# Image 1 loaded from ScalarE's queue, landmark pooling by TensorE products, skip term made on GpSimd, last scan unit in halves

## The edit

The load of image 1 is issued from ScalarE's queue; the identity table goes to SyncE's queue with 32 more columns, a pooling pattern. The pooled rows are a product of the normalised rows with that pattern, copied by ScalarE, in place of a second transposition and a VectorE reduction. The skip term u * D is made on GpSimd for each image and added by transposing products at the head of the first sum, in place of a diagonal product late in the scan part. The last unit's scan, multiplication by C, sum, gating and output product are done by halves of the 256 inner channels, in separate banks.

```diff
 "PE": """
...
-        drive.4/1 sum.3/0 drive.6/0 sum.2/1 drive.5/1 sum.4/0 sum.5/0 sum.3/1 sum.4/1 drive.6/1 sum.6/0 skip/0
-        sum.5/1 turn_y/0 sum.7/0 skip/1 sum.6/1 out/0 turn_y/1 sum.7/1 g/0 out/1 g/1
+        drive.4/1 sum.3/0 drive.6/0 sum.2/1 drive.5/1 sum.4/0 sum.5/0 sum.3/1 sum.4/1 drive.6/1 sum.6/0
+        sum.5/1 turn_y/0 y.0/0 y.1/0 sum.6/1 out.0/0 out.1/0 turn_y/1 y.0/1 y.1/1 g/0 out.0/1 out.1/1 g/1
     """,
     "ACT": """
-        rstd0/0 rstd0/1 xn/0 landmarks/0 q/0 xn/1 v/0 landmarks/1 K_exp/0 v/1 q/1 N.0/0 N.1/0 NT.0/0 K_exp/1
+        rstd0/0 rstd0/1 pool/0 xn/0 landmarks/0 q/0 pool/1 xn/1 v/0 landmarks/1 K_exp/0 v/1 q/1 N.0/0 N.1/0 NT.0/0 K_exp/1
...
     """,
     "POOL": """
...
-        G.2/1 G.3/1 G.4/0 G.5/0 G.4/1 G.5/1 ffn1/0 diag.1/0 ffn1/1 diag.2/0 scan.0/0 scan.1/0 scan.0/1 scan.2/0
+        G.2/1 G.3/1 G.4/0 G.5/0 G.4/1 G.5/1 ffn1/0 skip/0 diag.1/0 ffn1/1 diag.2/0 scan.0/0 skip/1 scan.1/0 scan.0/1 scan.2/0
...
     """,
     "DVE": """
-        x/0 x/1 xn/0 xn/1 pool/0 landmarks/0 pool/1 K/0 landmarks/1 K_sum/0 N.0/0 N.1/0 K/1 N.0/1 NT.0/0 N.1/1
+        x/0 x/1 xn/0 xn/1 landmarks/0 K/0 landmarks/1 K_sum/0 N.0/0 N.1/0 K/1 N.0/1 NT.0/0 N.1/1
...
-        scan.4/0 scan.3/1 scan.5/0 scan.4/1 scan.6/0 drive.7/0 scan.5/1 scan.7/0 scan.6/1 drive.7/1 scan.7/1
-        gated/0 hc.7/1 out/0 gated/1 ffn2/0 out/1 ffn2/1
+        scan.4/0 scan.3/1 scan.5/0 scan.4/1 scan.6/0 drive.7/0 scan.5/1 last.0/0 last.1/0 scan.6/1 drive.7/1 last.0/1
+        hc.0/1 gated.0/0 gated.1/0 last.1/1 hc.1/1 out/0 gated.0/1 gated.1/1 ffn2/0 out/1 ffn2/1
     """,
...
@@ -103,8 +103,9 @@
     return tab, at
 
 
-TAB, TABW = table_layout(("ident", P), ("qmask", HH), ("kmask", HH),
+TAB, TABW = table_layout(("ident", P), ("pool", NL // TT), ("qmask", HH), ("kmask", HH),
                          ("part1", 1), ("part2", 1), ("pick", NS), ("halfsum", P))
+FIRST = P + NL // TT
 DFT, DFTW = table_layout(("cos", C), ("sin", C), ("nsin", C), ("icos", C), ("insin", C),
                           ("eye_sq", NL), ("eye_cube", NL))
 
@@ -120,6 +121,7 @@
     def put_dft(name, a):
         dft[:, DFT[name][0]:DFT[name][1]] = a
     put("ident", np.eye(P))
+    put("pool", p[:, None] // POOLED == np.arange(NL // TT)[None, :])
     put("halfsum", (p[:, None] // NL == p[None, :] // NL) / YS)
 
     in_half = p[:, None] // HS % HH == np.arange(HH)[None, :]
@@ -206,7 +208,7 @@
         bdt = sb("bdt", [P, DT])
         negA = sb("negA", [P, DT, NS])
         dskip = sb("dskip", [P, DT])
-        ddiag = sb("ddiag", [P, DT, P])
+        skip = each("skip", [P, DT, T])
         wout = sb("wout", [P, DT, C])
         wre = sb("wre", [P, P])
         wim = sb("wim", [P, P])
@@ -357,10 +359,10 @@
 
         @block.sync
         def _(sp):
-            for b in range(B):
-                sp.dma_start(xin[:, b], x[b].rearrange("(t p) c -> p t c", p=P)).then_inc(x_in[b], 16)
+            sp.dma_start(xin[:, 0], x[0].rearrange("(t p) c -> p t c", p=P)).then_inc(x_in[0], 16)
+            sp.dma_start(tb[:, 0:FIRST], tab[:, 0:FIRST]).then_inc(I["ident_in"], 16)
             sp.dma_start(wqkv[:, :], W_attn).then_inc(I["qkv_in"], 16)
-            sp.dma_start(tb[:, P:], tab[:, P:]).then_inc(I["tab_in"], 16)
+            sp.dma_start(tb[:, FIRST:], tab[:, FIRST:]).then_inc(I["tab_in"], 16)
 
             sp.wait_ge(x_in[B - 1], 16)
             for dst, src in ((df[:, :], dft), (wre[:, :], w_re), (wim[:, :], w_im), (wproj[:, :], W_proj),
@@ -426,10 +428,11 @@
                     keep_busy(bank(1, 2), IDLE["xn"][b])
                 pe.wait_ge(S["a_xn_ready"], b + 1)
 
-                for k in range(2):
-                    for t in range(TT):
-                        mm = pe.transpose(bank(b, k)[:, t * P:(t + 1) * P], a_xn[b][:, t, :], ident)
+                for t in range(TT):
+                    mm = pe.matmul(bank(b, 1)[:, t * (NL // TT):(t + 1) * (NL // TT)], a_xn[b][:, t, :], const("pool"),
+                                   start=True, stop=True)
                 mm.then_inc(S["a_xT_ps"], 1)
+                turn(bank(b, 0), a_xn[b], S["a_xT_ps"])
 
             def landmarks(b):
                 pe.wait_ge(I["qkv_in"], 16)
@@ -744,62 +747,68 @@
 
                 if k in POOL_UNITS[b]:
                     pe.wait_ge(E["hc_ready"][b], k + 1)
+
+                def add_turned(a, first, last):
+                    for d in range(DT):
+                        for t in range(TT):
+                            mm = pe.matmul(bank(b, 0)[:, t * DI + d * P:t * DI + (d + 1) * P],
+                                           a[:, d, t * P:(t + 1) * P], ident, is_transpose=True,
+                                           start=(first and d == 0 and t == 0),
+                                           stop=(last and d == DT - 1 and t == TT - 1))
+                    return mm
                 if k == 0:
                     pe.wait_ge(S["duT_ready"], b + 1)
+                    pe.wait_ge(E["G_ready"][b], NITER + 2)
+                    add_turned(skip[b], True, False)
+                for n in range(NQ):
+                    mm = add_turned(hc[b][:, k % 2, :, n, :], False, k == NU - 2 and n == NQ - 1)
+                mm.then_inc(E["sum_ps"][b], 1)
+
+            def y_rows(b, d):
+
+                return bank(b, 1 - d)[:, 0:T]
+
+            def sum_last(b, d):
+
+                if NU - 1 in POOL_UNITS[b]:
+                    pe.wait_ge(E["hc_ready"][b], NU)
+                for n in range(NQ):
+                    if NU - 1 not in POOL_UNITS[b]:
+                        pe.wait_ge(S["last_hc"], NQ * d + n + 1)
+                    mm = pe.matmul(y_rows(b, d), ident, hc[b][:, (NU - 1) % 2, d, n, :], start=False, stop=(n == NQ - 1))
+                mm.then_inc(E["sum_ps"][b], 1)
+
+            def turn_y(b, _):
+
+                pe.wait_ge(S["yT_part_ready"], b + 1)
+                pe.wait_ge(E["dBu_ready"][b], NU)
                 for d in range(DT):
-                    for n in range(NQ):
-                        if k == NU - 1:
-                            if k not in POOL_UNITS[b]:
-                                pe.wait_ge(S["last_hc"], NQ * d + n + 1)
-                            mm = pe.matmul(bank(b, 1)[:, d * T:(d + 1) * T], ident, hc[b][:, k % 2, d, n, :],
-                                           start=False, stop=(d == DT - 1 and n == NQ - 1))
-                            continue
-                        for t in range(TT):
-                            mm = pe.matmul(bank(b, 0)[:, t * DI + d * P:t * DI + (d + 1) * P],
-                                           hc[b][:, k % 2, d, n, t * P:(t + 1) * P], ident, is_transpose=True,
-                                           start=(k == 0 and d == 0 and n == 0 and t == 0),
-                                           stop=(k == NU - 2 and d == DT - 1 and n == NQ - 1 and t == TT - 1))
-                mm.then_inc(E["sum_ps"][b], 1)
-
-            def skip_u(b, _):
-
-                last = [j for j in range(NU) if DRIVEN[b][j] == "D"]
-                if last:
-                    pe.wait_ge(E["dBu_ready"][b], last[-1] + 1)
-                else:
-                    pe.wait_ge(S["bc_hi"], 2 * b + 2)
-                pe.wait_ge(I["wconv_ready"], 1)
-                for d in range(DT):
-                    pe.matmul(bank(b, 1)[:, d * T:(d + 1) * T], ddiag[:, d, :], u[b][:, d, :],
-                              start=(d == 0), stop=False)
-
-            def turn_y(b, _):
-
-                pe.wait_ge(S["yT_part_ready"], b + 1)
+                    for t in range(TT):
+                        pe.matmul(y_rows(b, d)[:, t * P:(t + 1) * P], yT_part[b][:, t, d * P:(d + 1) * P], ident,
+                                  is_transpose=True, start=(t == 0), stop=False)
+
+            def project_out(b, d):
+                if d == 0:
+
+                    pe.wait_ge(E["h_ready"][b], NU)
+                    for t in range(TT):
+                        pe.matmul(bank(b, 2)[:, t * C:(t + 1) * C], x2T[b][:, t * P:(t + 1) * P], ident,
+                                  is_transpose=True, start=(t == 0), stop=False)
+                pe.wait_ge(S["ym_ready"], DT * b + d + 1)
                 for t in range(TT):
-                    for d in range(DT):
-                        pe.matmul(bank(b, 1)[:, d * T + t * P:d * T + (t + 1) * P],
-                                  yT_part[b][:, t, d * P:(d + 1) * P], ident, is_transpose=True,
-                                  start=False, stop=False)
-
-            def project_out(b, _):
-                pe.wait_ge(S["yT_part_ready"], b + 1)
-                for t in range(TT):
-                    pe.matmul(bank(b, 0)[:, t * C:(t + 1) * C], x2T[b][:, t * P:(t + 1) * P], ident, is_transpose=True,
-                              start=(t == 0), stop=False)
-                for d in range(DT):
-                    pe.wait_ge(S["ym_ready"], DT * b + d + 1)
-                    for t in range(TT):
```

(94 more changed lines are left out.)

## The computation

```
x = x + attention(layernorm(x))      # 16 images of 256 x 128; 16 heads, 64 landmarks, iterative inverse (6 steps)
x = x + ffn(layernorm(x))            # real(ifft(fft(x) @ w)) + bias
x = x + mamba(layernorm(x))
x = x + ffn(layernorm(x))

landmarks(t) = t.reshape(B, nh, 64, T // 64, hs).mean(axis=3)        # of q and k

# mamba: 256 inner channels d, 16 states n, T = 256 steps
x_, res = split(x @ W_in);  u = silu(causal_conv4(x_) + conv_b)
delta, Bm, Cm = split(u @ W_x);  delta = softplus(delta @ W_dt + b_dt)
state[d, n] = exp(delta * A) * state + delta * Bm * u                # step by step over T
y[t, d]     = sum_n state[d, n] * Cm[t, n]
y = (y + u * D) * silu(res)                                          # u * D is the skip term
out = y @ W_out
```

## Baseline

| | |
|---|---|
| median of 3 executions | 145.4 us (145.27 to 147.39) |
| the profiled execution: span of its slowest core | 143.9 us |
| spans of the 8 cores in it | 142.9 to 143.9 us |
| granted TensorE clock, cores | 0.996 to 1.000 |

### Profiler output for the unedited kernel

One profiled execution on the slowest core, in us unless ns is written; L12 is line 12 of the kernel. 1 busy time (PEld: TensorE's weight loads), 2 busy tenths in 40 slices (PEclk: granted clock), 3 DMA queues, 4 the chain that ended last, 5 costly groups with the idle time before them and its releaser, 6 DMA issues.

```text
span 143.9 us, 4114 instructions; the slowest of 8 cores (142.9 to 143.9 us)
## 1 busy us (share of the span) xinstructions
PE 130.4 (91%) x1681; PEld 104.3 (72%) x1681; DVE 117.2 (81%) x213; ACT 92.2 (64%) x233; POOL 60.8 (42%) x59
## 2 busy tenths in 40 slices
PE   6689999999999999999889858578999999999991
PEld 2277877869697978795677636456788899999990
DVE  0757998467889897689778999599999999999873
ACT  3244898143647474644379979799999999940301
POOL 8000566114651541300000600606999989997000
PEclk9999999999999999999999999999999999999999
DMA  4798720000000000000000070077625323200011
GB/s 91 115 228 121 107 75 0 5 0 7 5 5 0 5 5 5 5 0 5 0 0 0 12 209 11 5 67 224 145 43 178 68 82 46 100 5 0 0 33 40
DMA packets 8050, 7.37 MB, mean 51 GB/s; under 512 B 2496, under 2 KB 5728, under 8 KB 8032
## 3 DMA queue, kind: packets, MB, share of 16 engines
q1 hardware_dynamic: 7888, 7.05, 22.7%
q10 hardware_dynamic: 144, 0.07, 0.2%
HBM read 6.82 MB, written 0.29 MB: 49 GB/s over the span
## 4 chain that ended last, share of the span: by engine, by line
PE 71%; DVE 18%; ACT 3%; issue 3%; DMA 3%; DVEq 0%; SPq 0%
PE PS L724 11%; PE PS L758 7%; PE PS L544 6%; PE PS L547 4%; DVE arena L1453 3%; PE PS L554 3%; PE PS L595 3%; PE PS L483 3%; PE PS L601 3%; PE PS L493 3%; PE PS L679 3%; DMA xin<-in_L_attn_a_x 3%; PE PS L754 2%; DVE conv L1378 2%; PE PS L415 2%
## 5 line engine op out<-in xcount | busy, mean ns | idle before, releaser
L1176 POOL TENSOR_TENSOR arena<-arena,c_ring 128x1024 f32<-128x1024 f32 x15 | 35.1, 2363 | 15.0 <-DVE arena L1453 14.1
L1453 DVE TENSOR_TENSOR_SCAN arena<-arena,PS 128x1024 f32<-128x1024 f32 x16 | 35.9, 2277 | 0.7 <-PE PS L724 0.6
L1050 ACT ACTIVATE arena<-delta_all,negA 128x255 f32<-128x255 f32 x64 | 26.5, 498 | 0.2 <-DVE arena L1453 0.2
L1149 POOL TENSOR_TENSOR work<-work 128x432 f32<-128x432 f32 (+1 forms) x12 | 11.5, 969 | 26.5 <-DVE work L1286 26.5
L544 PE MATMUL PS<-work 64*64 64x72 f32 x576 | 21.6, 225 | 0.0
L544 PEld LDWEIGHTS PS<-work 64*64 64x64 f32 x576 | 19.3, 133 | 0.1
L724 PE MATMUL PS<-arena 128*128 128x256 f32 x80 | 19.0, 384 | 0.2 <-DVE arena L1453 0.2
L867 ACT ACTIVATE arena<-PS 128x512 f32<-128x512 f32 (+1 forms) x12 | 8.9, 746 | 13.1 <-PE PS L758 6.3
L724 PEld LDWEIGHTS PS<-arena 128*128 128x128 f32 x80 | 14.4, 190 | 3.0 <-issue 1.3
L758 PE MATMUL PS<-tb,arena 128*128 128x128 f32 x112 | 14.1, 273 | 0.2 <-POOL arena L1176 0.2
L758 PEld LDWEIGHTS PS<-tb,arena 128*128 128x128 f32 x112 | 12.8, 141 | 1.3 <-POOL arena L1176 0.4
(11 more groups left out here) (195 smaller groups left out, 275.2 us busy)
## 6 DMA issues: line engine op xcount, KB each, us to landing
c_ring<-c_dram SPq DMA_DIRECT2D x16, 256.0 KB, 4.5
df<-in_dft SPq DMA_DIRECT2D x1, 384.0 KB, 3.5
xin<-in_L_attn_a_x SPq DMA_DIRECT2D x2, 128.0 KB, 3.4
win<-in_L_attn_b_W_in SPq DMA_DIRECT2D x1, 256.0 KB, 6.2
convw_b<-in_L_attn_b_conv_w SPq DMA_DIRECT2D x1, 256.0 KB, 6.1
xT<-in_xT SPq DMA_DIRECT2D x2, 128.0 KB, 2.4
out_x<-m_xn SPq DMA_DIRECT2D x2, 128.0 KB, 1.8
wqkv<-in_L_attn_a_W_attn SPq DMA_DIRECT2D x1, 192.0 KB, 4.2
```

Source lines behind the costliest of these rows:

```text
L1050: ins = act.activation(dA[b][:, k % 2, d, n, 1:T], delta[b][:, d, 1:T], ACT.Exp, scale=negA[:, d, NQ * k + n:NQ * k + n + 1])
L1149: pool.tensor_tensor(Gz[b][:, 0:LINE, c0:ZC], Gz[b][:, 0:LINE, c0:ZC], Sz[b][:, 0:LINE, c0:ZC], ALU.subtract).then_inc(E["G_ready"][b], 1)
L1176: pool.tensor_tensor(hc[b][:, k % 2].rearrange("p d n t -> p d (n t)"), hst[b][:, k % 2].rearrange("p d n t -> p d (n t)"), c_ring[b][:, k ...
L1453: dve.tensor_tensor_scan(flat(hst[b][:, k % 2]), flat(dA[b][:, k % 2]), flat(driven(b)), 0.0, ALU.mult, ALU.add).then_inc(E["h_ready"][b], 1)
```

## Forecast, written ahead of the run

Bound by engines in turn: a dependent chain, TensorE from about 10 us, then TensorE, VectorE and GpSimd tied from 103 us. -0.5 + 0.3 + 0.5 - 0.45 = -0.15, slightly more from halves: 145.1 us against 145.4, range 144.3 to 145.9.

## Measured

Change in run time: +1.4%.

| | before | changed |
|---|---|---|
| median of 4 executions | 145.34 us (145.13 to 147.39) | 147.36 us (146.5 to 148.16) |
| ratio of the times | | 1.0141, 95% interval 1.008 to 1.0202 |
| span of the slowest core, profiled execution | 143.9 us | 144.7 us |
| spans of the 8 cores in it | 142.9 to 143.9 us | 144.0 to 144.7 us |

The kernel became slower. Its four executions took 146.5, 146.6, 148.12 and 148.16 us. In the last two, one or two cores had a span of 146.1 to 146.4 us and a mean granted TensorE clock of 0.988; all other cores stood at 145.0 us or less. So there are two things to explain: a loss that every core has, and TensorE clock that single cores lose.

What follows compares the result with a forecast made beforehand.

Steps and rivals of the forecast that it cites:

- into a gap: Scan stage: the skip product moved to GpSimd falls into a gap there and is free.
- 0.5 us of gain from the start: Start: second load queue removes most of image 1's 0.36 us wait, pooled rows come earlier; 0.5 us gained in all.
- 0.3 us and 0.5 us lost to TensorE's skip transposes: Scan stage, before each image's first sum: four transposes of 0.5 us; image 0 loses 0.3 us, image 1 0.5 us.
- 0.45 us where the skip product stood in front of a sum: Tail: without the four-matmul skip product, the sum after GpSimd's last product starts some 0.45 us earlier.
- nothing from the halves: Tail: halves free output banks sooner, but TensorE's products remain and gating is already hidden; nothing counted.
- a little more from the halves: Final sum: an unsized extra gain from the halves, added to -0.15 us to reach 145.1 us.
- strongest rival: Start gains nothing as loads slow each other, transposes hit the tied chain, split scans add overhead: 146.1 us; no chance given.

## Review

### Why the prediction was wrong

The kernel took 147.36 us where 145.1 us had been forecast, and 145.34 us before. "Mean core span" below is the mean span of the cores that kept TensorE's clock: 143.1 us before, 144.5 us changed. The main cause of the slowdown is the skip term's new way: about 1.45 us, of which only 0.8 us had been counted. GpSimd's two products cost 0.85 us (with them left out of the changed kernel the mean core span fell from 144.5 to 143.7 us; added to the kernel before, with nothing reading them, they took the time up by a factor of 1.0084, interval 1.0034 to 1.0133). The eight skip transposes on TensorE cost 0.6 us (left out: 0.55 us less). Neither is paid back: the earlier load gains some 0.2 us and the end 0.3 us, and the new pooling costs 0.4 us.

- The prediction had the skip product on GpSimd fall "into a gap" and be "free". This is the step that failed: a cost of 0.85 us was put at nothing. GpSimd was idle at both places, but VectorE was not, and it stood still until GpSimd was done: a tensor_scalar (a tile with one number added) of 2 columns went from 0.16 to 1.00 us, a cast from 0.28 to 0.62 us, both ending within 0.15 us of GpSimd's product. On all 8 cores of every profiled execution the stretch from image 0's statistics after the attention to VectorE's product `du` of image 1 took 31.93 to 31.97 us without GpSimd's products and 32.78 to 32.81 us with them. Of the first wait 0.51 us reached the convolution products of image 1, of the second all 0.34 us. The gap had been looked for on the engine that takes the work, not on the one it shares something with. The Trainium skill, "SBUF — State Buffer", section "SBUF: two separate sides", says that VectorE and GpSimd share one pair of SBUF ports as an exclusive lock, held for a whole instruction, for VectorE's instructions in a two-port mode or (against a GpSimd instruction that reads SBUF) with two SBUF inputs. The traces agree: the two instructions that waited read and write SBUF alone, and a scalar_tensor_tensor with one operand in PSUM ran from 92.46 to 92.92 us beside GpSimd's product without being longer (0.46 us, 0.47 before).
- The prediction took 0.5 us of gain from the start. The load's gain was real: changing the queues alone gave a ratio of 0.9967 (0.9944 to 0.9989). The pooling's gain was not. The prediction saw that image 1's transposes stand in front of the landmark products, but gave TensorE's new work no length: the pooling products with their transposes take 0.88 us (0.63 + 0.25) where the four transposes took 0.66 us. From VectorE's first normalisation to the landmark products it is about 2.65 us instead of 2.42 us on the cores at full clock. With loads and pooling changed together, and nothing else, the mean core span was 143.3 us, 0.2 us more than before: the start cost time. The slowest cores of the two profiled executions alone, which show -0.40 us at the end of the attention, flattered the change, since the old one had a late load; over all their cores it is 61.86 us before and 61.83 us changed, and the mean span of that one execution of the kernel before, 143.4 us, is 0.3 us above the mean of the others.
- Not foreseen at all: TensorE's clock. With the pooling alone changed, 8 of 32 core spans were over 145 us and the four executions took 147.01 to 150.75 us; with the queues alone changed, none of 80 was. Of all the kernels run, those with pooling products had 34 of 256 core spans more than 1.25 us over their median, those with VectorE's reduction 17 of 464. In the changed kernel's four executions it was 3 of 32, at 146.1 to 146.4 us and a mean clock of 0.988, and they make the difference between 146.55 us and the other two times near 148.1 us. That these three come from the pooling is not shown: the kernel before with GpSimd's products alone added had 6 of 80 such cores, of the same size. Why the new pooling, with six weight loads on TensorE for each image instead of four, tips the grant is not settled.
- The prediction counted 0.3 us and 0.5 us lost to TensorE's skip transposes. That is right in kind, a little high. The delay of image 1's drive was 0.15 us, that in the packed stage 0.47 us; without the transposes the stretch from `du` of image 1 to GpSimd's last product went back from 38.29 to 37.68 us, exactly its length before. The 0.3 us came from a misread row: the picking product of the kernel before ended at 96.96 us, 0.32 us ahead of VectorE's drive at 97.28 us, which started as VectorE's own scan ended (2.28 us from 95.08 us). The transposes used up this slack first.
- The prediction gained 0.45 us where the skip product stood in front of a sum, and nothing from the halves. The sum now starts 0.06 us after GpSimd's last product instead of 0.49 us, and 0.1 us of that is lost again up to the last sum. Net 0.32 us. The halves bring the last gating forward (0.54 us later than before, where the last sum is 0.73 us later), but not the output product behind it (0.73 us later), which agrees with the nothing that was counted; VectorE's two half scans take 1.22 and 1.21 us where the whole one took 2.29 us. The halves were not run alone. The prediction's own terms add up to 145.25 us; the 145.1 us took "a little more from the halves", for which it had counted nothing.

The sum for the slowest cores of the profiled executions is -0.40 + 0.85 + 0.61 - 0.32 = +0.74 us, against 0.8 us between the two spans. Over all executions the start counts +0.2 us instead, which gives 0.2 + 0.85 + 0.61 - 0.32 = 1.34 us, and the mean core span rose by 1.35 us. The executions with every core at full clock rose by 1.1 to 1.3 us (146.55 us, against 145.45 us in the experiments and 145.27 us for the three fastest beside the changed kernel). The rest of the 2.0 us between the medians is lost TensorE clock. Of the 0.4 us that the new pooling adds to the mean core span, about 0.2 us stays unexplained. A changed kernel with the old pooling and the new queues was not run.

The strongest rival that the prediction named, at 146.1 us, came nearer than the forecast: a start that gains nothing, both transposes on the tied chain, and overhead of the split scans. The first two happened, but the start's gain was not lost to loads that slow each other, since the new queues alone were faster; and the rival too had GpSimd's products free.

### What to carry to other kernels

Before work is moved to an idle GpSimd, read VectorE's rows in the same stretch. Here a tensor_scalar and a cast from SBUF to SBUF waited for the end of the GpSimd instruction, however small they were, and on a dependent chain 0.85 us of 1.18 us of waiting was paid. When products replace products, price them with their weight loads, not by their columns: four instructions of 32 columns took 0.63 us, four of 128 columns 0.66 us. A start stage with idle time on TensorE needs all cores of several executions looked at, since one core on half clock sets the time.

### What the runs showed of the hardware

- A core's mean granted clock can read 1.000 while its products run at half speed: on the core of 148.6 us the landmark products (L442) took 0.95 us instead of 0.55 us at a recorded clock of 1.00 in every stretch from 2 to 20 us. On another run's core, recorded at 0.50 in this stretch, they took the same 0.95 us. The duration of a known group is the surer sign. The Trainium skill, "TensorE: Matmul & The Clock Gate", section "Seeing it yourself", warns that the recorded clock events have been seen to be unreliable on trn2; this core agrees.
- Lost clock came in two sizes: about 2 us (cores of 144.9 to 146.4 us) and about 5 us (148.3 to 149.5 us), with a single core of 147.5 us between them. Of the cores over 147 us, 19 of 20 were in kernels with the pooling products.
